# Filtered cross attention in a twelve-layer decoder: who sums, scales, averages and turns the attention weights

**Profile.** One profiled execution on the slowest core, in us unless ns is written; L12 is line 12 of the kernel. 1 busy time (PEld: TensorE's weight loads), 2 busy tenths in 40 slices (PEclk: granted clock), 3 DMA queues, 4 the chain that ended last, 5 costly groups with the idle time before them and its releaser, 6 DMA issues.

```text
span 1410.6 us, 18777 instructions
## 1 busy us (share of the span) xinstructions
PE 1291.8 (92%) x6888; PEld 713.9 (51%) x6908; DVE 733.7 (52%) x2008; ACT 501.4 (36%) x1114; POOL 249.0 (18%) x324
## 2 busy tenths in 40 slices
PE   7999999969999999999899899999999855889999
PEld 4664444447635444466465535445554543545443
DVE  4744333334556333775775545434765597435433
ACT  2454222323255222264264145233455221024233
POOL 0115000140104000000000103898244021000000
PEclk9999999969899999999999689999899755989999
DMA  7000100100000101000000000100300001000110
GB/s 275 2 1 17 51 22 23 48 1 3 2 0 1 48 32 37 8 2 2 0 2 1 1 1 1 45 30 1 120 1 1 1 2 52 1 0 1 32 43 15
DMA packets 8265, 32.64 MB, mean 23 GB/s; under 512 B 1296, under 2 KB 2416, under 8 KB 7536
## 3 DMA queue, kind: packets, MB, share of 16 engines
q1 hardware_dynamic: 8176, 31.46, 6.2%
HBM read 30.67 MB, written 0.52 MB: 22 GB/s over the span
## 4 chain that ended last, share of the span: by engine, by line
PE 83%; issue 7%; DVE 7%; ACT 2%; POOL 1%; DMA 0%; POOLq 0%; SPq 0%; DVEq 0%; ACTq 0%
PE bank L212 76%; PE bank L548 3%; DVE arena L1157 1%; PE bank L1710 1%; PE bank L575 1%; POOL arena L3066 1%; PE bank L731 0%; POOL probs L3070 0%; DMA early_params<-in_params_l0a 0%; PE bank L1020 0%; DVE arena L1855 0%; PE bank L2046 0%; DVE arena L324 0%; ACT hidden L2164 0%; PE bank L1742 0%
## 5 line engine op out<-in xcount | busy, mean ns | idle before, releaser
L2623 DVE TENSOR_TENSOR arena<-arena,bank 128x512 f32<-128x512 f32 (+1 forms) x240 | 160.5, 686 | 286.5 <-PE bank L212 168.0
L212 PE MATMUL bank<-arena 128*32 128x16 f32 (+14 forms) x1972 | 251.8, 415 | 48.8 <-ACT probs L3009 14.1
L212 PE MATMUL bank<-h,expert_weights 128*128 128x512 f32 (+1 forms) x536 | 261.9, 593 | 0.0
L212 PE MATMUL bank<-arena,expert_weights 128*128 128x512 f32 (+1 forms) x480 | 237.8, 592 | 0.8
L212 PEld LDWEIGHTS bank<-arena 32*128 32x128 f32 (+5 forms) x1972 | 145.1, 191 | 114.8 <-issue 28.2
L212 PEld LDWEIGHTS bank<-h,expert_weights 128*128 128x128 f32 (+1 forms) x536 | 99.9, 188 | 123.9 <-issue 119.4
L212 PEld LDWEIGHTS bank<-arena,expert_weights 128*128 128x128 f32 (+1 forms) x480 | 91.0, 190 | 109.3 <-issue 95.2
L2512 ACT ACTIVATE arena<-bank 128x512 f32<-128x512 f32 (+1 forms) x112 | 66.8, 597 | 198.1 <-PE bank L212 198.1
L212 PE MATMUL bank<-scaled_h,expert_weights 128*128 128x512 f32 x168 | 85.8, 592 | 0.0
L2512 ACT ACTIVATE arena<-bank,params_l3f 128x512 f32<-128x512 f32 x64 | 43.4, 687 | 69.0 <-PE bank L212 68.9
L2512 ACT ACTIVATE arena<-bank,params_l2f 128x512 f32<-128x512 f32 x64 | 43.5, 687 | 66.1 <-PE bank L212 66.0
(11 more groups left out here) (339 smaller groups left out, 1834.5 us busy)
## 6 DMA issues: line engine op xcount, KB each, us to landing
expert_weights<-in_l0f_experts SPq DMA_DIRECT2D x8, 768.0 KB, 4.3
expert_weights<-in_l1f_experts SPq DMA_DIRECT2D x8, 544.0 KB, 3.6
expert_weights<-in_l2f_experts SPq DMA_DIRECT2D x8, 512.0 KB, 3.5
early_params<-in_dft SPq DMA_DIRECT2D x2, 2048.0 KB, 10.3
expert_weights<-in_l3f_experts SPq DMA_DIRECT2D x8, 512.0 KB, 3.5
early_params<-in_params_l2a SPq DMA_DIRECT2D x1, 2061.5 KB, 10.9
params_l3x<-in_params_l3x SPq DMA_DIRECT2D x1, 1288.5 KB, 13.5
early_params<-in_params_l0x SPq DMA_DIRECT2D x1, 1024.5 KB, 7.8
```

Source lines behind the costliest of these rows:

```text
L212: return self.nc.tensor.matmul(out, lhsT, rhs, start=start, stop=stop, skip_group_check=True)
L2623: v.tensor_tensor(self.slot(k), self.slot(k), other, ALU.mult).then_inc(self.hidden_ready, 1)
```

**Starting point.**

| what | value |
|---|---|
| median of 3 runs | 1411.78 us |
| profiled execution, its own time | 1412.35 us |
| profiled execution, span | 1410.6 us |
| TensorE busy over the span | 1291.8 us (92%) |
| VectorE busy over the span | 733.7 us (52%) |
| ScalarE busy over the span | 501.4 us (36%) |
| GpSimd busy over the span | 249.0 us (18%) |
| 1118 to 1184 us: VectorE busy | 62.16 of 66.00 us |
| 1118 to 1184 us: ScalarE busy | 16.60 of 66.00 us |
| 1118 to 1184 us: TensorE busy, its granted clock | 40.41 of 66.00 us, 0.57 |
| 1184 to 1200 us: TensorE busy, its granted clock | 9.69 of 16.00 us, 0.52 |

**Computes.**

```python
Q = (x_text @ Wq).reshape(Bb, Tt, H, DH)                 # H = 4, DH = 32
K = (x_vision @ Wk).reshape(Bb, Gg, H, DH)               # Gg = 77
scores = jnp.einsum('bthd,bghd->bhtg', Q, K) / np.sqrt(DH).astype(np.float32)
topv, topi = jax.lax.top_k(scores, K_TOP)                # K_TOP = 32
probs = jax.nn.softmax(topv, axis=-1)
attn = jnp.zeros_like(scores).at[bi, hi, ti, topi].set(probs)
attn_mean = attn.mean(axis=1)
c_t = jnp.einsum('btg,bgd->btd', attn_mean, x_vision @ Wv)
c_t = c_t * text_mask[..., None]
scale_in, shift_in = jnp.split(c_t @ W_film_in + b_film_in, 2, axis=-1)
x = x * (1.0 + mod_gate * scale_in) + mod_gate * shift_in
y = s4d(x, ...)
```

**Patch.** VectorE keeps the search and one reciprocal of four sums per tile, after the third round of the next tile's search. ScalarE negates the peaks, sums each head's masked exponentials with four activations that accumulate, and scales each head by the reciprocal with four more. TensorE adds up the four heads and turns them in one go: four float32 products per tile, accumulated in PSUM, against an identity matrix that GpSimd has multiplied beforehand by the token mask and 1/4. These products stand in TensorE's program two score tiles later, those of the last two tiles after the taps' transform and the first product with the values. The kept peaks of the first round get a double buffer.

```diff
@@ tensor
+            if t >= 2:
+                self.turn_average(pe, t - 2)
...
         for i in range(2):
-            for j in range(TT):
-                t = i * TT + j
-                pe.wait_ge(self.attn_ready, t + 1)
-                last = c.nc.tensor.transpose(c.bank[2 + i][0:L, j * P:(j + 1) * P], self.attn[:, t, :],
-                                             c.const("ident"))
-            last.then_inc(self.attn_turned, 1)
+            if i == 1:
+                self.turn_average(pe, NT - 2)
+                self.turn_average(pe, NT - 1)
             pe.wait_ge(self.attn_t_ready, i + 1)
@@ scalar
             act.wait_ge(self.peak_ready, t + 1)
-            if t >= 2:
-                act.wait_ge(self.attn_ready, t - 1)
+            top = c.totals[:, 32 * (t % 2):32 * (t % 2) + 32].rearrange("p (h k) -> p h k", h=4)[:, :, 0]
+            c.nc.scalar.activation(c.peaks[:, 4 * (t % 2):4 * (t % 2) + 4], top, ACT.Identity,
+                                   scale=-1.0).then_inc(self.negated, 1)
+            act.wait_ge(self.negated, t + 1)
...
             if 2 <= t <= 5:
                 self.taps.scalar_take(act, t - 2)
+            if t:
+                self.scale_by_sums(act, t - 1)
+        self.scale_by_sums(act, NT - 1)
...
+    def turn_average(self, pe, t):
+
+        c, b, j = self.c, t // TT, t % TT
+        pe.wait_ge(self.attn_ready, t + 1)
+        if t == 0:
+            pe.wait_ge(self.kept_tokens_ready, NT)
+        for h in range(4):
+            last = c.mm(c.bank[2 + b][0:L, j * P:(j + 1) * P], self.scaled[:, t % 2, h * L:(h + 1) * L],
+                        self.kept_tokens[:, t, :], start=(h == 0), stop=(h == 3))
+        last.then_inc(self.attn_turned, 1)
+
+    def scale_by_sums(self, act, t):
+        c = self.c
+        probs, sums = c.probs[:, t % 2, :], c.peaks[:, 40 + 4 * (t % 2):44 + 4 * (t % 2)]
+        act.wait_ge(self.masked, t + 1)
+        for h in range(4):
+            cut = slice(h * L, (h + 1) * L)
+            last = c.nc.scalar.activation(probs[:, cut], probs[:, cut], ACT.Identity, accum_out=sums[:, h:h + 1])
+        last.then_inc(self.summed, 1)
+        act.wait_ge(self.inverted, t + 1)
+        if t >= 2:
+            act.wait_ge(self.attn_turned, t - 1)
+        for h in range(4):
+            cut = slice(h * L, (h + 1) * L)
+            last = c.nc.scalar.activation(self.scaled[:, t % 2, cut], probs[:, cut], ACT.Identity,
+                                          scale=sums[:, h:h + 1])
+        last.then_inc(self.attn_ready, 1)
+
@@ search
-            if i == 0:
-
-                dve.wait_ge(c.dve_step, found[3])
-                v.tensor_scalar(c.peaks[:, 4 * (t % 2):4 * (t % 2) + 4],
-                                top.rearrange("p (h k) -> p h k", h=4)[:, :, 0], -1.0, None,
-                                ALU.mult).then_inc(self.peak_ready, 1)
...
-            if i == 1 and t:
-                self.average(dve, t - 1)
+            if i == 2 and t:
+                self.invert_sums(dve, t - 1)
...
+    def invert_sums(self, dve, t):
+        sums = self.c.peaks[:, 40 + 4 * (t % 2):44 + 4 * (t % 2)]
+        dve.wait_ge(self.summed, t + 1)
+        self.c.nc.vector.reciprocal(sums, sums).then_inc(self.inverted, 1)
@@ pool
+        for t in range(NT):
+            v.tensor_scalar(self.kept_tokens[:, t, :], c.const("ident"), c.masks_f[:, NT + t:NT + t + 1], 0.25, ALU.mult,
+                            ALU.mult).then_inc(self.kept_tokens_ready, 1)
...
-    def average(self, dve, t):
-
-        c, v = self.c, self.c.nc.vector
-        probs, total = c.probs[:, t % 2, 0:4 * L].rearrange("p (h l) -> p h l", h=4), c.totals[:, 0:4]
-        dve.wait_ge(self.masked, t + 1)
-        c.dve_then(dve, v.tensor_reduce(total, probs, AX.X, ALU.add))
-        c.dve_then(dve, v.reciprocal(total, total))
-
-        c.dve_then(dve, v.tensor_scalar(total, total, c.masks_f[:, NT + t:NT + t + 1], 0.25, ALU.mult, ALU.mult))
-        c.dve_then(dve, v.tensor_scalar(self.attn[:, t, :], probs[:, 0, :], total[:, 0:1], None, ALU.mult))
-        for h in range(1, 4):
-            last = v.scalar_tensor_tensor(self.attn[:, t, :], probs[:, h, :], total[:, h:h + 1], self.attn[:, t, :],
-                                          ALU.mult, ALU.add)
-            if h < 3:
-                c.dve_then(dve, last)
-        last.then_inc(self.attn_ready, 1)
@@ vector
-        self.average(dve, NT - 1)
+        self.invert_sums(dve, NT - 1)
         for i in range(2):
-            dve.wait_ge(self.attn_turned, i + 1)
+            dve.wait_ge(self.attn_turned, TT * (i + 1))
```

More of the change, by code:

```diff
@@ L2841, in __init__ @@
         self.v = c.part(n1 + 160, B, D)
-        self.attn = c.part(n1 + 512, NT, L)
         self.attn_t = c.part(n1 + 1152, N)
@@ L2851, in __init__ @@
         self.spectrum = c.part(scratch, 8, 2 * D)
+        self.kept_tokens, self.scaled = c.part(scratch + 1280, NT, P), c.part(scratch + 2304, 2, 4 * L)
+        self.kept_tokens_ready = c.sem("l3x_kept_tokens_ready")
+        self.negated = c.sem("l3x_peaks_negated")
+        self.summed = c.sem("l3x_summed")
+        self.inverted = c.sem("l3x_sums_inverted")
         self.product = c.part(scratch + 3072, 8, 2 * D)
@@ L3025, in scalar @@
         self.ln.scalar(act, self.norm_out)
+    def turn_average(self, pe, t):
[23 more added lines that the diff above has]
+        last.then_inc(self.attn_ready, 1)
     def search(self, dve, t):
         c, v = self.c, self.c.nc.vector
-        work, top = self.work[:, t % 2, :], c.peaks[:, 8:40]
+        work = self.work[:, t % 2, :]
+        first, later = c.totals[:, 32 * (t % 2):32 * (t % 2) + 32], c.peaks[:, 8:40]
         def step(instruction):
@@ L3037, in search @@
         dve.wait_ge(self.work_ready, t + 1)
+        if t >= 2:
+            dve.wait_ge(self.negated, t - 1)
         replaced = [c.dve_steps] * 4
@@ L3040, in search @@
             found = []
+            top = later if i else first
             for h in range(4):
                 dve.wait_ge(c.dve_step, replaced[h])
-                found.append(step(v.max(top[:, 8 * h:8 * h + 8], work[:, h * L:(h + 1) * L])))
-            if i == 0:
-                dve.wait_ge(c.dve_step, found[3])
-                v.tensor_scalar(c.peaks[:, 4 * (t % 2):4 * (t % 2) + 4],
-                                top.rearrange("p (h k) -> p h k", h=4)[:, :, 0], -1.0, None,
-                                ALU.mult).then_inc(self.peak_ready, 1)
+                largest = v.max(top[:, 8 * h:8 * h + 8], work[:, h * L:(h + 1) * L])
+                if i == 0 and h == 3:
+                    largest.then_inc(self.peak_ready, 1)
+                else:
+                    found.append(step(largest))
             for h in range(4):
-                dve.wait_ge(c.dve_step, found[h])
+                if i == 0 and h == 3:
+                    dve.wait_ge(self.peak_ready, t + 1)
+                else:
+                    dve.wait_ge(c.dve_step, found[h])
                 cut = slice(h * L, (h + 1) * L)
```

**After the run.** The kernel now needs 1.3% less time.

The changed kernel takes 1394.05 us (median of 4 runs, 1391.25 to 1397.39), the kernel before 1411.63 us (4 runs). The ratio is 0.9865, with a 95% interval of 0.9837 to 0.9892: 17.6 us less by the medians. The forecast of 1399 us was 5 us too high, and the time lies just under its range.

What follows compares the result with a forecast made beforehand. VectorE was taken to bound the stage, with ScalarE second. Shorter periods gain 13 us, the last search about 0.5; the route behind adds 1 to 2, partly given back: net about 13, so 1399 us, range 1395 to 1406.

Steps and rivals of the forecast that it cites:

- That VectorE bounds the searches, and that average and negation leave its path: In the searches: VectorE busy 62.16 of 66.00 us; average (2.15 us) and negation (about 0.2) leave it each tile.
- The reciprocal at 0.2 us: On VectorE in each tile: a reciprocal of about 0.2 us comes back, leaving VectorE alone about 5.95 us per tile.
- ScalarE as the second bound, with periods of 6.2 us: In the searches: the next scores' copy waits behind ScalarE's sums (about 1.8 us) and scaling, making periods about 6.2 us.
- Seven periods that shrink from 8.12 us, and 0.5 us from the last search: In the searches: seven periods of about 6.2 us instead of 8.12 gain 13 us, the last search about 0.5.
- A route behind the last search that grows by 1 to 2 us, with an unsized part given back by the clock: Behind the last search: late transform, first product and two turnings add about 1 to 2 us; gapless TensorE returns part.
- The strongest way to slower, a change of ScalarE's function table in each tile: On ScalarE: Exp and Identity alternate, two loads of 1.28 us or more per tile; about 1418 us, chance of slower 0.03.

**Why the prediction was right in direction and too small.**

The main cause of the gain is VectorE's time. The searches are a chain on VectorE, and the average of the tile before stood in the middle of each but the first. It took 2.15 us there, and the negation with its waits took about 0.3. Without them one tile takes 5.87 us instead of 8.12, and the eight searches 47.9 us instead of 62.8. With an unused copy of the old average put back on VectorE, and TensorE's work kept in its place behind the last search, the kernel took 1409.36 us instead of 1394.05: 15.3 us, most of the gain of 17.6.

The second cause is TensorE's clock behind the last search. Before, TensorE stood idle for 11.87 us and then ran the value and film products at a granted clock of 0.50. Now it is busy up to the first product, and runs them at 1.00, each value product in about 1.1 us instead of 2.07. The route from the last search to the modulation fell from 15.4 to 12.3 us, though two turnings were added to it. With three quarters of the transform ahead of it left out, 48 matmuls less, it was 2.0 us longer again. With the transform held back in the kernel before, and nothing else changed, it was 2.4 us shorter.

The forecast took about 13.5 us from the searches and gave 0.5 back behind them, 13 in all. The searches gave 15.0, and what lies behind them gave 2.5 more (3.1 less up to the modulation, 0.6 more after it). So 1.5 us of the miss are in the searches and 3 behind them.

Point by point:

- **That VectorE bounds the searches, and that average and negation leave its path: right.** They were sized at 2.15 and 0.2 us, and measured at 2.15 and 0.3.
- **The reciprocal at 0.2 us: too high.** Its record lasts 0.17, but the next search overlaps it, and the path grows by 0.09.
- **ScalarE as the second bound, with periods of 6.2 us: wrong, by about 1 us over seven periods.** The step counted an accumulator's read of 204 ns on top of each activation, 1.8 us for four sums. They take 1.1 us, one each 0.25 us. ScalarE then waits 0.9 to 1.4 us for the reciprocal, so its sums have slack. Six of the periods took 5.71 to 5.92 us and one 6.98, together 42.2 us, where seven of 6.2 are 43.4. With the copy taken out from behind the scaling, the period fell by only 0.1 us, and the searches together by 0.2. The engine that holds VectorE up once is TensorE: with the turning added it needs 7.6 us a tile while the taps are made, against 6.0 before, which costs one wait of 1.25 us.
- **Seven periods that shrink from 8.12 us, and 0.5 us from the last search: miscounted both ways.** The first tile's period had no average in it. It took 5.92 us before and 5.71 after, so only six periods gained, 12.6 us with the first. The seventh average stood in the last search, which fell from 8.08 to 5.72 us: 2.4 and not 0.5. That the searches as a whole came within 1.5 us of their forecast is in part luck, as one count was too high and the other too low.
- **A route behind the last search that grows by 1 to 2 us, with an unsized part given back by the clock: wrong, and the larger miss.** This is the step that put the forecast above the measured time. The first product, at 2.07 us, and two turnings of about 1.7 each were priced at 0.50 of the clock, though the forecast itself had the transform run up to them. At 1.00 the 18 matmuls of the first product and both turnings take 2.77 us. With 4.68 us of idle time ahead they took 5.49. The route shrank by 3.1 us.
- **The strongest way to slower, a change of ScalarE's function table in each tile: did not occur.** The negations, exponentials, sums and scalings of all eight tiles run behind a single table load of 1.28 us, ahead of the first exponentials, as the exponentials did before. The Trainium skill, in "ScalarE: Activation LUTs", section "Table sets: the hidden batching unit", says that identity and copy are in every set; the trace agrees.

On the clock, the Trainium skill, in "TensorE: Matmul & The Clock Gate", section "What's actually happening", says that the gate passes more or fewer pulses according to how busy the array has been lately. The rows behind the last search agree: 0.50 behind 11.87 us of idle time, 1.00 behind 8.90 us without a gap.

**What to carry to other kernels.**

Where a search or another chain on one engine sets the pace, work that stands in its middle is worth its full wall time, waits included, when it moves to engines with slack; read that slack from the target's waits after the move, not from a sum of its record durations. A late, long piece of TensorE work can be worth keeping right ahead of a chain of short products, since what the products cost depends on whether it reaches up to them. Price products behind a move at both levels of the clock, and put both into the range.

**What the runs showed that was not expected.**

- Small gaps went with a lower clock, and not in proportion. Behind idle times of 0.66 and 0.90 us ahead of the first product, the stretch up to the modulation ran at a mean granted clock of 1.00 and 0.82, behind 2.61 at 0.72, behind 3.65 at 0.52 and behind 4.68 at 0.70 (0.50 for its first 5.5 us). Each is from one profiled execution.
- A TensorE without gaps is not always granted the high clock. While the taps are made in the changed kernel its records fill 7.60 of 7.60 us (1124.2 to 1131.8), and the clock is 0.50.
- An `ACTIVATION_READ_ACCUMULATOR` of 0.18 to 0.19 us costs almost nothing on top of an activation of 77 columns, when activations that accumulate follow each other: they start 0.25 us apart, four in 1.1 us, and plain exponentials of 77 columns take 0.97 us for four.
- The part of the kernel ahead of the change varied by up to 8.7 us from kernel to kernel in the profiled executions (first search from 1117.3 to 1126.0 us), and the part behind it came in two lengths, 211.3 to 212.2 us in six of the kernels and 219.3 in two, from the first modulation to the end. The executions of one kernel differ as much: with the transform held back in the kernel before, three took 1408.9 to 1410.5 us and seven 1416.0 to 1422.1. A change worth 3 us can't be read from one span; it can from its own stretch.
